# A product of r * ah in split precision in place of a native float32 product, in a recurrent recommender kernel

## The chip, the cores and the metric

The kernel runs on one core of a Trainium2 chip. The time is device microseconds from launch to end; lower is better. Three runs of the kernel before gave 534.31, 534.36 and 534.70 us.

## What is computed

For B = 512 users, a GRU with 128 hidden units reads T = 50 embeddings; the states are scored by a small attention network against a candidate; a second recurrence, whose update gate is scaled by that score, reads the states; a small dense network ends it. All in float32.

```python
def gru_step(h, x):                       # 50 steps
    r = sigmoid(i_r + h_r); z = sigmoid(i_z + h_z)
    n = tanh(i_n + r * h_n)
    return (1 - z) * n + z * h
def aug_step(h, xa):                      # 50 steps, x = state of the GRU, s = score
    x, s = xa
    cat = concatenate([x, h], axis=1)
    r = sigmoid(cat @ aug_Wr + aug_br)
    u = s * sigmoid(cat @ aug_Wu + aug_bu)
    h_hat = tanh(concatenate([r * h, x], axis=1) @ aug_Wh + aug_bh)
    return (1 - u) * h + u * h_hat
```

The change touches `r * h` of aug_step and its product with the first half of aug_Wh.

## The kernel before, in words

Everything is kept transposed: a state is one tile of 128 partitions (hidden units) by 512 columns (users), and one matrix product is one 128x128 weight against 512 columns. Eight PSUM banks of 128x512 hold the sums: ps_r, ps_z, ps_nx, ps_nh for the GRU, ps_a (reset gate), ps_au (update gate) and ps_x (candidate) for the second recurrence, ps_att for the attention.

Precision is made in two ways. A **native** product multiplies float32 by float32 in one matmul instruction, which the profile records as two. A **split** product (`exact`, L990 to 994) takes three matmuls in the type float32r: both operands are given as a rounded part (_hi) and a remainder (_lo), and hi*hi, lo*hi and hi*lo are summed in PSUM. The rounded part of a state is made on ScalarE by a copy into float32r, the remainder on VectorE by a subtraction: h_hi and h_lo (L448, L756) for the GRU's state h, ah_hi and ah_lo (L453, L762) for the second recurrence's state ah, x_hi on ScalarE and x_lo on GpSimd for the input (L427, L368). The weights are split once, at the start (L640 to 646), for the first SPLIT = 11 blocks; W_AHH, the block against r * ah, is number 11 and is not among them. Its product in a step, `aug_new_state` (L1079), is native.

Both recurrences run in one loop. Step t does step t of the GRU and step t - LAG (LAG = 5) of the second recurrence. Steps 0 to 7 are written out one by one as an opening (the second recurrence's product with W_AHH occurs in steps 6 and 7 of it); steps 8 to 49 follow one pattern, `steady_step`, in hardware loops of eight steps with a written-out end; steps 50 to 54 are `closing_step`, in which only the second recurrence is left, in two halves of 256 columns. Every fourth step (t % 4 = 0) also starts the attention of a group of four states, and the next step (t % 4 = 1) ends it.

The order of each engine is written by hand, and every engine works its list in order; semaphores tie the lists. In a steady step:

- TensorE (L1240): reset_state (the GRU's r from h, 3 passes; its third waits for h_lo), new_state 3, attention_3 in some steps, new_input 3, update_state 3, the attention products in some steps, aug_reset_input 3, aug_reset_state 3, aug_update_input 3, aug_update_state 3, attention_2 in some steps, reset_input of the next step 3, aug_new_input 3, **aug_new_state** (waits for rh), update_input of the next step 3.
- ScalarE (L551): r (L432), ah_hi, the score in some steps, x_hi, the gate z (L438), n (L443), the reset gate ps_a (L458), the update gate ps_au (L464), h_hi (L448), two parts of the attention in some steps, and the candidate's tanh, hhat (L469), which waits for ps_x.
- VectorE (L900): rhn (L717), ah_lo, n_pre (L725), zh (L731), in an attention step three operations of the first layer (first one att_v, L664), the share of n (L740), **rh** = reset gate * ah (L770), h (L749), scale of the update gate by the score (L699), h_lo (L756), keep (L777), the turn of x for t + 2 (L692), one operation of the attention in some steps, take (L787), which waits for hhat, and the new ah (L795). In a score step (t % 4 = 1) scale stands behind h_lo.
- GpSimd: four indirect gathers, the product hc of state and candidate, x_lo. SP: the transfers that turn x through DRAM and spread the scores.

rh is written on VectorE, and aug_new_state waits for it alone:

```python
pe.wait_ge(rh_ready, later(RING * i + k - LAG))
mm(ps_x[:], w[:, W_AHH, :], rh[:], start=False, stop=True).then_inc(ah_done, 1)
```

Of the kernel before, what the change touches and what calls it, by code (L numbers as in the profile page):

```python
# [21 lines left out]
B = 512  # L22
P = 128
# [7 lines left out]
LAG = 5  # L31
FIRST = LAG + 3
RING = 8
# [15 lines left out]
SPLIT = W_AHH  # L49
# [3 lines left out]
def recommender(nc, recent_idx, user_idx, cand_idx, user_emb, cand_emb, recent_emb,  # L53
                weights, small, att_w1, att_w2, att_w3, dnn_w2, dnn_w3, dnn_bias, out):
    fp32 = mybir.dt.float32
    fp32r = mybir.dt.float32r
    i32 = mybir.dt.int32
    ALU = mybir.AluOpType
    ACT = mybir.ActivationFunctionType

    with ExitStack() as ctx:
        def sb(name, shape, dt=fp32):
            return ctx.enter_context(nc.sbuf_tensor(name, shape, dt))
# [3 lines left out]


        w = sb("w", [P, WEIGHTS, P])
        w_hi = sb("w_hi", [P, SPLIT, P], fp32r)  # L70
        w_lo = sb("w_lo", [P, SPLIT, P], fp32r)
        sm = sb("sm", [P, SMALL])
        bias_r = sb("bias_r", [P, 1])
        bias_z = sb("bias_z", [P, 1])
# [45 lines left out]
        zn = sb("zn", [P, B])  # L120
# [16 lines left out]
        ar = sb("ar", [P, B])  # L137
        au = sb("au", [P, B])
        su = sb("su", [P, B])
        rh = sb("rh", [P, B])  # L140
        hhat = sb("hhat", [P, B])
        keep = sb("keep", [P, B])
        take = sb("take", [P, B])

        dy = sb("dy", [P, B])
        dn = sb("dn", [P, B])
# [14 lines left out]
        def bank(name):  # L161
# [3 lines left out]
        ps_x, ps_att, ps_au = bank("ps_x"), bank("ps_att"), bank("ps_au")  # L165
# [3 lines left out]
        fix_idx_loaded, input_w_loaded, rest_w_loaded = map(  # L169
            sem, ("fix_idx_loaded", "input_w_loaded", "rest_w_loaded"))  # L170
# [10 lines left out]
        setup_step, w_ready, bias_ready, gru_zeroed = map(  # L181
            sem, ("setup_step", "w_ready", "bias_ready", "gru_zeroed"))
# [12 lines left out]
        ar_done, au_done, ah_done = map(sem, ("ar_done", "au_done", "ah_done"))  # L195
        ar_ready, au_ready, hhat_ready = map(sem, ("ar_ready", "au_ready", "hhat_ready"))
        ah_hi_ready, ah_lo_ready = map(sem, ("ah_hi_ready", "ah_lo_ready"))
        rh_ready, su_ready, keep_ready, take_ready, ah_ready, constants_set = map(
            sem, ("rh_ready", "su_ready", "keep_ready", "take_ready", "ah_ready", "constants_set"))
        dnn1_done, dnn2_done, dnn3_done, dnn_step, var_ready, std_ready, y_ready, stored = map(  # L200
# [7 lines left out]
        def exists(i, k):  # L208

            return 0 <= RING * i + k < T if isinstance(i, int) else True  # L210
# [6 lines left out]
        def ends_group(i, k):  # L217

            return exists(i, k) and (k % G == G - 1 or (isinstance(i, int) and RING * i + k == T - 1))
# [16 lines left out]
        def homed(i, k):  # L236

            return exists(i, k) and not (isinstance(i, int) and RING * i + k == T - 1)
# [14 lines left out]
        def later(s, piece=1):  # L253

            return aug_count(s, piece) - 1
# [162 lines left out]
        def _(act):  # L418
# [26 lines left out]
            def round_h(i, k):  # L445

                act.wait_ge(h_ready, RING * i + k + 1)
                nc.scalar.activation(h_hi[:, k % RING, :], h[:, k % RING, :], ACT.Copy).then_inc(h_hi_ready, 1)  # L448
# [6 lines left out]
            def aug_reset(i, k):  # L455

                act.wait_ge(ar_done, later(RING * i + k - LAG))
                nc.scalar.activation(ps_a[:], ps_a[:], ACT.Sigmoid, bias=col(AUG_R)).then_inc(ar_ready, 1)  # L458

            def aug_update(i, k):  # L460

                gate = ps_au if homed(i, k) else au
                act.wait_ge(au_done, RING * i + k - LAG + 1)
                nc.scalar.activation(gate[:], ps_au[:], ACT.Sigmoid, bias=col(AUG_U)).then_inc(au_ready, 1)  # L464

            def aug_candidate(i, k, source):

                act.wait_ge(ah_done, aug_count(RING * i + k - LAG))
                nc.scalar.activation(hhat[:], source[:], ACT.Tanh, bias=col(AUG_H)).then_inc(hhat_ready, 1)  # L469
# [66 lines left out]
            aug_reset(0, 6)  # L536
            aug_update(0, 6)
            round_h(0, 6)
            aug_candidate(0, 6, ps_x)

            reset_gate(0, 7)
# [4 lines left out]
            aug_reset(0, 7)  # L546
            aug_update(0, 7)
            round_h(0, 7)
            aug_candidate(0, 7, ps_x)

            def steady_step(i, k):  # L551
                reset_gate(i, k)
                round_ah(i, k)
                if scores_later(i, k):
                    make_score(group(i, k - 2))
                if exists(i, k + 1):
                    split_x(i, k + 1)
                update_gate(i, k)
                candidate(i, k)
                aug_reset(i, k)  # L560
                aug_update(i, k)
                round_h(i, k)
                if ends_group(i, k - 1):
                    negative_parts(group(i, k - 1))
                aug_candidate(i, k, ps_x)
# [38 lines left out]
        def _(dve):  # L604
# [83 lines left out]
            def turn_x(i, k):  # L688

                dve.wait_ge(x_squared[k % SLOTS], 16 * (P // SQUARE) * ((RING // SLOTS) * i + k // SLOTS  # L690
                                                                       - (TURNED + SLOTS - 1 - k % SLOTS) // SLOTS + 1))
                nc.vector.transpose(x_t[:, k % 2, :], x_square[:, k % SLOTS, :]).then_inc(x_turned, 1)  # L692
# [19 lines left out]
            def reset_term(i, k):  # L712

                t = RING * i + k
                dve.wait_ge(nh_done, t)
                dve.wait_ge(r_ready, t + 1)
                nc.vector.scalar_tensor_tensor(out=rhn[:], in0=ps_nh[:], scalar=col(HH_N), in1=r[:],  # L717
                                               op0=ALU.add, op1=ALU.mult).then_inc(rhn_ready, 1)
# [46 lines left out]
            def aug_reset_term(i, k, cols=slice(0, B), p=1, gate=ps_a):  # L765
# [4 lines left out]
                nc.vector.tensor_tensor(rh[:, cols], gate[:, cols], ah[:, (k - LAG - 1) % 2, cols], ALU.mult)\  # L770
                    .then_inc(rh_ready, 1)

            def aug_keep(i, k, cols=slice(0, B)):

                scaled = ps_au if homed(i, k) else su
                dve.wait_ge(su_ready, RING * i + k - LAG + 1)
                nc.vector.scalar_tensor_tensor(out=keep[:, cols], in0=scaled[:, cols], scalar=1.0,  # L777
                                               in1=ah[:, (k - LAG - 1) % 2, cols],
                                               op0=ALU.subtract, op1=ALU.mult).then_inc(keep_ready, 1)

            def aug_take(i, k, cols=slice(0, B), p=1):

                s = RING * i + k - LAG
                scaled, taken = (ps_au, ps_au) if homed(i, k) else (su, take)
                dve.wait_ge(hhat_ready, aug_count(s, p))
                dve.wait_ge(keep_ready, later(s, p))
                nc.vector.tensor_tensor(taken[:, cols], scaled[:, cols], hhat[:, cols], ALU.mult).then_inc(take_ready, 1)  # L787

            def aug_state(i, k, cols=slice(0, B), p=1):

                s = RING * i + k - LAG
                taken = ps_au if homed(i, k) else take
                dve.wait_ge(keep_ready, later(s, p))
                dve.wait_ge(take_ready, later(s, p))
                nc.vector.tensor_tensor(ah[:, (k - LAG) % 2, cols], taken[:, cols], keep[:, cols], ALU.subtract)\  # L795
                    .then_inc(ah_ready, 1)
# [14 lines left out]
            for j in range(G):  # L811
                last = nc.vector.tensor_tensor(w1_c[:, j, :], w1[:, 1, :], w1[:, 2, :], ALU.subtract)
            last.then_inc(att_w_ready, 1)
            reset_term(0, 1)
            new_sum(0, 1)
            split_x(0, 2)
# [61 lines left out]
            scale(0, 6)  # L878
            state_rest(0, 6)
            aug_keep(0, 6)  # L880
            aug_take(0, 6)
            turn_x(0, 8)
            reset_term(0, 7)
# [8 lines left out]
            scale(0, 7)  # L892
            state_rest(0, 7)
            aug_keep(0, 7)
            turn_x(0, 9)
            aug_take(0, 7)
            product(0, 5)
# [2 lines left out]
            def steady_step(i, k):  # L900
                reset_term(i, k)
                aug_state_rest(i, k)
                new_sum(i, k)
                old_share(i, k)
                if ends_group(i, k - 1):
                    first_sum(group(i, k - 1))
                    first_output(group(i, k - 1))
                new_share(i, k)
                aug_reset_term(i, k)
                state(i, k)  # L910
                if not starts_group(i, k - LAG):
                    scale(i, k)
                state_rest(i, k)
                if starts_group(i, k - LAG):
                    scale(i, k)
                aug_keep(i, k)
                if exists(i, k + 2):
                    turn_x(i, k + 2)
                if ends_group(i, k - 1):
                    second_output(group(i, k - 1))  # L920
                aug_take(i, k)
                aug_state(i, k)
# [58 lines left out]
        def _(pe):  # L981
# [96 lines left out]

            def aug_new_state(i, k):  # L1079

                pe.wait_ge(rh_ready, later(RING * i + k - LAG))
                mm(ps_x[:], w[:, W_AHH, :], rh[:], start=False, stop=True).then_inc(ah_done, 1)  # L1082

            def attention_states(i, k):

# [135 lines left out]
            aug_update_state(0, 6)  # L1221
            reset_input(0, 7)
            update_input(0, 7)
            pe.wait_ge(rest_w_loaded, 16)
            aug_new_state(0, 6)

            reset_state(0, 7)
# [180 lines left out]
```

## Time and profile before

| | |
|---|---|
| median of 3 runs | 534.36 us (534.31 to 534.70) |
| profiled execution | 532.02 us |
| its span (first to last instruction) | 530.1 us |
| granted TensorE clock, mean | 0.999 of full |
| TensorE busy | 510.6 us, 96%, 2129 matmul records |
| VectorE busy | 465.7 us, 88% |
| ScalarE busy | 310.7 us, 59% |
| GpSimd busy | 319.2 us, 60% |

Busy time is the sum of the instructions' times on an engine; waits aren't in it. Matmuls overlap in the timeline (a pass is drawn longer than its distance to the next), so the distance between the starts of two passes in the chain of waits tells what one costs. The same holds to a lesser degree on VectorE and ScalarE: an operation is drawn 0.6 to 0.7 us long, and the next may start some 0.1 us before it ends.

### The profile page before, as it was taken

How to read it: one execution, taken by the hardware profiler on the slowest of the kernel's cores; microseconds unless marked ns; L12 is line 12 of the kernel's file. 1: busy time of each engine (PE TensorE's matmuls, PEld its weight loads, DVE VectorE, ACT ScalarE, POOL GpSimd, SP SyncE). 2: the span in 40 equal slices, each digit the busy share in tenths (PEclk: the TensorE clock that was granted, in tenths of full speed). 3: DMA queues.
4: the chain of work that ended last, by engine and by line, in shares of the span. 5: the costliest groups of instructions: out<-in, count | busy, mean ns of one | idle time of the engine just before them, and what ended most of it. 6: DMA issues, size and time to landing. Idle time of an engine off the chain costs nothing.

```text
span 530.1 us, 7231 instructions
## 1 busy us (share of the span) xinstructions
PE 510.6 (96%) x2129; PEld 347.5 (66%) x2129; DVE 465.7 (88%) x775; ACT 310.7 (59%) x503; POOL 319.2 (60%) x311
## 2 busy tenths in 40 slices
PE   3899999999999999999999999999999999999987
PEld 1454766766766766766766767767766767756674
DVE  5479899899999998998998998998998998998565
ACT  1455666666666566566656656665656656664453
POOL 6777776775775775776676666666766763511000
PEclk9999999999999999999999999999999999999999
DMA  5423773763853743753744655655436535302100
GB/s 119 52 56 46 168 137 68 158 103 64 167 96 77 167 84 96 139 88 111 121 95 124 114 79 136 108 95 135 93 90 145 90 86 130 40 2 80 41 0 1
DMA packets 126625, 50.36 MB, mean 95 GB/s; under 512 B 94678, under 2 KB 116567, under 8 KB 126604
## 3 DMA queue, kind: packets, MB, share of 16 engines
q1 hardware_dynamic: 119948, 36.47, 30.0%
q0 software_dynamic: 6656, 13.64, 17.2%
q8 instruction: 9, 0.15, 0.1%
q14 instruction: 12, 0.10, 0.1%
HBM read 38.97 MB, written 11.12 MB: 94 GB/s over the span
## 4 chain that ended last, share of the span: by engine, by line
PE 83%; DVE 8%; ACT 3%; issue 3%; DMA 2%; POOL 1%; DVEq 0%; ACTq 0%
PE ps_x L1082 6%; PE ps_z L992 4%; PE ps_z L994 4%; PE ps_z L993 4%; PE ps_au L993 4%; PE ps_au L992 4%; PE ps_au L994 4%; PE ps_a L1061 3%; PE ps_a L1058 2%; PE ps_nx L992 2%; PE ps_a L992 2%; PE ps_att L1104 2%; PE ps_att L1089 2%; PE ps_att L1100 2%; PE ps_r L992 2%
## 5 line engine op out<-in xcount | busy, mean ns | idle before, releaser
L353 POOL DMA_INDIRECT rows<-recent_emb,idx_now x152 | 148.8, 979 | 35.1 <-issue 27.6
L368 POOL TENSOR_TENSOR x_lo<-x_t,x_hi 128x512 fp32r<-128x512 f32 x42 | 54.4, 1294 | 71.8 <-ACT x_hi L427 71.8
L376 POOL TENSOR_TENSOR hc<-h,cand_t 128x512 f32<-128x512 f32 x44 | 57.7, 1311 | 39.3 <-DVE h_lo L756 38.0
L353 POOL DMA_INDIRECT rows<-recent_emb,idx_all x48 | 47.5, 990 | 15.9 <-issue 13.6
L453 ACT ACTIVATE ah_hi<-ah 128x512 fp32r<-128x512 f32 x44 | 27.8, 633 | 48.6 <-DVE ah L795 48.5
L432 ACT ACTIVATE r<-ps_r,bias_r 128x512 f32<-128x512 f32 x50 | 34.4, 688 | 34.6 <-PE ps_r L1034 29.4
L756 DVE TENSOR_TENSOR h_lo<-h,h_hi 128x512 fp32r<-128x512 f32 x50 | 35.0, 701 | 13.5 <-ACT h_hi L448 13.5
L448 ACT ACTIVATE h_hi<-h 128x512 fp32r<-128x512 f32 x50 | 31.5, 630 | 25.3 <-DVE h L749 24.4
L1082 PE MATMUL ps_x<-rh,w 128*128 128x512 f32 x88 | 44.9, 591 | 0.0
L443 ACT ACTIVATE n<-n_pre,sm 128x512 f32<-128x512 f32 x50 | 36.0, 720 | 12.2 <-DVE n_pre L725 12.2
L469 ACT ACTIVATE hhat<-ps_x,sm 128x512 f32<-128x512 f32 x44 | 30.3, 688 | 15.8 <-PE ps_x L1082 15.8
L464 ACT ACTIVATE ps_au<-ps_au,sm 128x512 f32<-128x512 f32 x44 | 29.1, 662 | 17.1 <-PE ps_au L994 15.7
L717 DVE SCALAR_TENSOR_TENSOR rhn<-ps_nh,sm,r 128x512 f32<-128x512 f32 x49 | 36.4, 743 | 2.4 <-ACT r L432 2.1
L992 PE MATMUL ps_z<-x_hi,w_hi 128*128 128x512 f32 x49 | 36.7, 748 | 0.3 <-DVE h L749 0.2
L740 DVE SCALAR_TENSOR_TENSOR ps_z<-ps_z,n 128x512 f32<-128x512 f32 x45 | 31.3, 696 | 5.4 <-ACT n L443 4.1
L458 ACT ACTIVATE ps_a<-ps_a,sm 128x512 f32<-128x512 f32 x44 | 28.7, 651 | 12.1 <-PE ps_a L1061 12.0
L731 DVE TENSOR_TENSOR zh<-ps_z,h 128x512 f32<-128x512 f32 x45 | 30.8, 684 | 3.7 <-ACT ps_z L438 3.7
L725 DVE TENSOR_TENSOR n_pre<-ps_nx,rhn 128x512 f32<-128x512 f32 x49 | 33.5, 685 | 0.5
L795 DVE TENSOR_TENSOR ah<-ps_au,keep 128x512 f32<-128x512 f32 x43 | 29.7, 691 | 4.3
L762 DVE TENSOR_TENSOR ah_lo<-ah,ah_hi 128x512 fp32r<-128x512 f32 x44 | 30.5, 693 | 1.6
L749 DVE TENSOR_TENSOR h<-zh,ps_z 128x512 f32<-128x512 f32 x45 | 30.5, 677 | 0.3
L699 DVE TENSOR_TENSOR ps_au<-ps_au,score_all 128x512 f32<-128x512 f32 x44 | 30.4, 690 | 0.0
(254 smaller groups left out, 1420.4 us busy)
## 6 DMA issues: line engine op xcount, KB each, us to landing
score_all<-score_dram SPq DMA_DIRECT2D x50, 256.0 KB, 3.9
x_dram<-rows SPq DMA_DIRECT2D x42, 256.0 KB
x_square<-x_dram SPq DMA_DIRECT2D x168, 64.0 KB, 2.4
rows<-recent_emb,idx_now POOLq DMA_INDIRECT x152, 3.6
rows<-recent_emb,idx_all POOLq DMA_INDIRECT x48, 3.4
w<-weights SPq DMA_DIRECT2D x1, 512.0 KB, 4.1
w<-weights SPq DMA_DIRECT2D x1, 256.0 KB, 3.9
score_dram<-score SPq DMA_DIRECT2D x13, 8.0 KB
```

The costliest lines, as they stand in the source:

```text
L353: nc.gpsimd.indirect_dma_start(rows[:, k % RING, c, :], None, recent_emb, bass.IndirectOffsetOnAxis(ap=indices[:, c:c + 1], axis=0))\
L368: nc.gpsimd.tensor_tensor(x_lo[:, k % 2, :], x_t[:, k % 2, :], x_hi[:, k % 2, :].bitcast(fp32), ALU.subtract).then_inc(x_lo_ready, 1)
L376: nc.gpsimd.tensor_tensor(hc[:, k % G, :], h[:, k % RING, :], cand_t[:], ALU.mult).then_inc(hc_ready, 1)
L432: nc.scalar.activation(r[:], ps_r[:], ACT.Sigmoid, bias=bias_r[:]).then_inc(r_ready, 1)
L443: nc.scalar.activation(n[:], n_pre[:], ACT.Tanh, bias=col(IH_N)).then_inc(n_ready, 1)
L717: nc.vector.scalar_tensor_tensor(out=rhn[:], in0=ps_nh[:], scalar=col(HH_N), in1=r[:], op0=ALU.add, op1=ALU.mult).then_inc(rhn_ready, 1)
L725: nc.vector.tensor_tensor(n_pre[:], ps_nx[:], rhn[:], ALU.add).then_inc(n_pre_ready, 1)
L756: nc.vector.tensor_tensor(h_lo[:, k % RING, :], h[:, k % RING, :], h_hi[:, k % RING, :].bitcast(fp32), ALU.subtract).then_inc(h_lo_ready, 1)
L992: mm(ps[:, cols], w_hi[:, block_, :], hi[:, cols], start=start, stop=False)
L993: mm(ps[:, cols], w_lo[:, block_, :], hi[:, cols], start=False, stop=False)
L994: return mm(ps[:, cols], w_hi[:, block_, :], lo[:, cols], start=False, stop=stop)
L1082: mm(ps_x[:], w[:, W_AHH, :], rh[:], start=False, stop=True).then_inc(ah_done, 1)
```

## The change

W_AHH is split like the other weights: w_hi and w_lo grow by one block, and VectorE makes both parts of it at the start (a copy and a subtraction, placed ahead of the GRU's step 1). In the opening steps 6 and 7 and in every steady step ScalarE makes rh_hi behind round_h, VectorE makes rh_lo behind aug_keep, and TensorE does three passes, of which the first waits for rh_hi and the third for rh_lo. TensorE's wait for the last weights before the product of step 6 becomes a wait for their split. The tile `take` goes; the closing steps use `zn` for it, and keep the native product.

```diff
-        w_hi = sb("w_hi", [P, SPLIT, P], fp32r)
-        w_lo = sb("w_lo", [P, SPLIT, P], fp32r)
+        w_hi = sb("w_hi", [P, SPLIT + 1, P], fp32r)
+        w_lo = sb("w_lo", [P, SPLIT + 1, P], fp32r)
...
+        rh_hi = sb("rh_hi", [P, B], fp32r)
+        rh_lo = sb("rh_lo", [P, B], fp32r)
...
-        take = sb("take", [P, B])
...
+            def round_rh(i, k):
+
+                act.wait_ge(rh_ready, RING * i + k - LAG)
+                nc.scalar.activation(rh_hi[:], rh[:], ACT.Copy).then_inc(rh_hi_ready, 1)
+
...
             round_h(0, 6)
+            round_rh(0, 6)
             aug_candidate(0, 6, ps_x)
...
                 round_h(i, k)
+                round_rh(i, k)
                 if ends_group(i, k - 1):
                     negative_parts(group(i, k - 1))
                 aug_candidate(i, k, ps_x)
...
+            def aug_reset_rest(i, k):
+
+                dve.wait_ge(rh_hi_ready, RING * i + k - LAG)
+                nc.vector.tensor_tensor(rh_lo[:], rh[:], rh_hi[:].bitcast(fp32), ALU.subtract).then_inc(rh_lo_ready, 1)
+
...
-                scaled, taken = (ps_au, ps_au) if homed(i, k) else (su, take)
+                scaled, taken = (ps_au, ps_au) if homed(i, k) else (su, zn)
...
+            dve.wait_ge(rest_w_loaded, 16)
+            nc.vector.tensor_copy(w_hi[:, W_AHH, :], w[:, W_AHH, :]).then_inc(setup_step, 1)
+            dve.wait_ge(setup_step, 3)
+            nc.vector.tensor_tensor(w_lo[:, W_AHH, :], w[:, W_AHH, :], w_hi[:, W_AHH, :].bitcast(fp32),
+                                    ALU.subtract).then_inc(last_w_ready, 1)
             reset_term(0, 1)
...
                 aug_keep(i, k)
+                aug_reset_rest(i, k)
                 if exists(i, k + 2):
                     turn_x(i, k + 2)
...
             def aug_new_state(i, k):
 
-                pe.wait_ge(rh_ready, later(RING * i + k - LAG))
-                mm(ps_x[:], w[:, W_AHH, :], rh[:], start=False, stop=True).then_inc(ah_done, 1)
+                s = RING * i + k - LAG
+                pe.wait_ge(rh_hi_ready, s)
+                mm(ps_x[:], w_hi[:, W_AHH, :], rh_hi[:], start=False, stop=False)
+                mm(ps_x[:], w_lo[:, W_AHH, :], rh_hi[:], start=False, stop=False)
+                pe.wait_ge(rh_lo_ready, s)
+                mm(ps_x[:], w_hi[:, W_AHH, :], rh_lo[:], start=False, stop=True).then_inc(ah_done, 1)
...
-            pe.wait_ge(rest_w_loaded, 16)
+            pe.wait_ge(last_w_ready, 1)
             aug_new_state(0, 6)
```

## Rows read from the trace of the kernel before

**Rows 1.** The page: busy time and share of each engine; the chain that ended last.

```profile
PE 510.6 (96%) x2129; PEld 347.5 (66%) x2129; DVE 465.7 (88%) x775; ACT 310.7 (59%) x503; POOL 319.2 (60%) x311
...
PE 83%; DVE 8%; ACT 3%; issue 3%; DMA 2%; POOL 1%; DVEq 0%; ACTq 0%
```

**Rows 2.** Stretches by engine: us, then busy time and instructions of each, clock, DMA.

```profile
core 0: us, PE busy (x) PEld busy (x) DVE busy (x) ACT busy (x) POOL busy (x), PEclk, DMA share, GB/s
...
221.87:260.53 38.66, 38.63 (x162) 26.72 (x161) 35.92 (x57) 24.25 (x40) 26.24 (x26) 1.00 0.55 109
...
490.00:518.00 28.00, 26.12 (x129) 19.77 (x127) 17.61 (x47) 13.79 (x26) 0.00 (x0) 1.00 0.06 20
```

**Rows 3.** Chain of waits, 221 to 261: start us, us, engine, tile, line.

```profile
221.87 0.23 PE ps_r L1031
...
222.33 0.23 PE ps_r L1034
...
225.81 0.48 PE ps_a L1061
...
229.04 0.86 PE ps_x L1082 x2
...
230.60 0.23 PE ps_r L1031
...
235.20 0.43 PE ps_a L992
...
241.95 0.23 PE ps_r L1031
...
245.86 0.23 PE ps_a L992
...
251.53 0.23 PE ps_r L1031
...
260.53 0.23 PE ps_r L1031
```

**Rows 4.** Timeline of VectorE and ScalarE around the product (start us, us).

```profile
227.75 0.68 DVE L770 TENSOR_TENSOR rh<-ps_a,ah 128x512 f32<-128x512 f32 x1
...
222.60 0.69 ACT L432 ACTIVATE r<-ps_r,bias_r 128x512 f32<-128x512 f32 x1 [0.70 <-PE ps_r L1034]
...
229.06 0.63 ACT L448 ACTIVATE h_hi<-h 128x512 fp32r<-128x512 f32 x1 [0.69 <-DVE h L749]
```

**Rows 5.** Groups by line, TensorE: the product of rh.

```profile
L1082 PE MATMUL ps_x<-rh,w 128*128 128x512 f32 x88 | 44.9, 591 | 0.0
```

**Rows 6.** Timeline of VectorE, plain step at 221.87.

```profile
224.27 0.74 DVE L717 SCALAR_TENSOR_TENSOR rhn<-ps_nh,sm,r 128x512 f32<-128x512 f32 x1
...
225.05 0.69 DVE L762 TENSOR_TENSOR ah_lo<-ah,ah_hi 128x512 fp32r<-128x512 f32 x1
...
230.40 0.68 DVE L777 SCALAR_TENSOR_TENSOR keep<-ps_au,ah 128x512 f32<-128x512 f32 x1
...
231.00 0.70 DVE L692 STREAM_TRANSPOSE x_t<-x_square 128x512 f32<-128x512 f32 x1
```

**Rows 7.** Timeline of VectorE, attention step at 230.60.

```profile
235.59 0.68 DVE L664 TENSOR_TENSOR att_v<-ps_att,att_c 128x512 f32<-128x512 f32 x1
...
240.93 0.69 DVE L777 SCALAR_TENSOR_TENSOR keep<-ps_au,ah 128x512 f32<-128x512 f32 x1
```

**Rows 8.** Timeline of VectorE and ScalarE, score step at 241.95.

```profile
246.74 0.69 DVE L731 TENSOR_TENSOR zh<-ps_z,h 128x512 f32<-128x512 f32 x1 [0.33 <-ACT ps_z L438]
...
251.58 0.69 DVE L777 SCALAR_TENSOR_TENSOR keep<-ps_au,ah 128x512 f32<-128x512 f32 x1
...
246.09 0.62 ACT L438 ACTIVATE ps_z<-ps_z,bias_z 128x512 f32<-128x512 f32 x1
```

**Rows 9.** Timeline of VectorE at the start.

```profile
6.37 0.56 DVE L645 TENSOR_TENSOR w_lo<-w,w_hi 128x384 fp32r<-128x384 f32 x1
...
22.05 0.75 DVE L717 SCALAR_TENSOR_TENSOR rhn<-ps_nh,sm,r 128x512 f32<-128x512 f32 x1 [1.53 <-ACT r L432]
```

More of the change, by code:

```diff
@@ L197, in recommender @@
         ah_hi_ready, ah_lo_ready = map(sem, ("ah_hi_ready", "ah_lo_ready"))
+        rh_hi_ready, rh_lo_ready, last_w_ready = map(sem, ("rh_hi_ready", "rh_lo_ready", "last_w_ready"))
         rh_ready, su_ready, keep_ready, take_ready, ah_ready, constants_set = map(
@@ L548, in _ @@
             round_h(0, 7)
+            round_rh(0, 7)
             aug_candidate(0, 7, ps_x)
@@ L791, in aug_state @@
                 s = RING * i + k - LAG
-                taken = ps_au if homed(i, k) else take
+                taken = ps_au if homed(i, k) else zn
                 dve.wait_ge(keep_ready, later(s, p))
@@ L880, in _ @@
             aug_keep(0, 6)
+            aug_reset_rest(0, 6)
             aug_take(0, 6)
@@ L894, in _ @@
             aug_keep(0, 7)
+            aug_reset_rest(0, 7)
             turn_x(0, 9)
```

## Prediction

> **What bounds the kernel now.** I read four views in this order. The busy shares first: TensorE is busy for 96% of the span, VectorE for 88%, and the chain that ended last lies on TensorE for 83% [rows 1]. So TensorE looks like the bound, with VectorE close behind. The stretches next: the four steps from 221.87 to 260.53 (38.66 us) hold 38.63 us of TensorE and 35.92 us of VectorE at a granted clock of 1.00 [rows 2]. Neither engine has much to give: VectorE has 2.7 us in four steps.
>
> The chain of waits then gives the steps themselves. A step begins with the first pass of reset_state (L1031): 221.87, 230.60, 241.95, 251.53, 260.53 [rows 3], so four steps take 8.73, 11.35, 9.58 and 9.00 us. 11.35 is the step that also starts a group's attention (t % 4 = 0, the attention step), 9.58 the one after it (t % 4 = 1, the score step), the other two are plain. From t = 8 to 49 there are 11 attention steps, 11 score steps and 10 of each plain one. In the same view a pass of the split products takes 0.23 us and the native product of rh takes 0.86 us [rows 3].
>
> Last the timeline around that product, because this is where the change puts two new links. In the plain step that begins at 221.87, rh is ready at 227.75 + 0.68 = 228.43 and the native product starts at 229.04 [rows 3, 4]: TensorE comes there 0.6 us after its operand, and so never waits. Behind it in TensorE's queue stand update_input (3 passes) and then the next step's reset_state, from which the whole recurrence of the GRU goes on.
>
> **What the change removes and adds.** It removes one native product per step, 44 of them (88 records, two to a product [rows 5]), and adds three passes for each: 0.86 - 3 x 0.23 = 0.17 us less of TensorE's time per step, 7.5 us in all.
>
> It adds on ScalarE a rounding rh_hi per step, queued behind round_h. The nearest row is h_hi, 128x512 from SBUF to fp32r, 0.63 us [rows 4]. ScalarE is 59% busy [rows 1], so the time itself is covered; the position is not. h_hi ends at 229.06 + 0.63 = 229.69, and the next copy on ScalarE ends some 0.5 us behind it (two in a row overlap by 0.1), at 230.2: 1.2 us after TensorE wants it at 229.04.
>
> It adds on VectorE a remainder rh_lo per step, queued behind aug_keep. The nearest row is ah_lo, the same kind of subtraction into fp32r: 0.69 us, of which its successor sees 0.60 (keep starts at 230.40, the next operation at 231.00) [rows 6]. In that step rh_lo would have begun at 231.00 and ended at 231.69, and the third pass needs it at 229.04 + 0.46 = 229.50. So the third pass comes some 2.2 us too late by the old times. VectorE's place decides, not ScalarE's: keep's slot ends 0.8 us after rh_hi is ready. The wait stands in TensorE's own queue, so update_input and the next reset_state wait too, although their operands are there. Nothing covers it.
>
> **The sum by steps.** I follow the loop from one reset_state to the next, with S for its start, in each kind of step.
>
> Plain step: reset_state's three passes end at S + 0.69 (222.33 + 0.23 - 221.87) [rows 3]; ScalarE's r starts 0.04 later, at 222.60, and takes 0.69 [rows 4], so S + 1.42; I give the handover to VectorE 0.04 again, so rhn starts at S + 1.46. (Before, rhn started at 224.27 = S + 2.40 [rows 6], since VectorE was late; now TensorE is the late one.) From rhn to keep VectorE takes 230.40 - 224.27 = 6.13, and keep's slot is 0.60 [rows 6]: rh_lo starts at S + 8.19 and ends at S + 8.88. A pass that waited for VectorE ends 0.55 after its operand: ah_lo ends at 225.05 + 0.69 = 225.74, and its pass at 225.81 + 0.48 = 226.29 [rows 3, 6]. So the product ends at S + 9.43, and update_input's three passes at S + 10.12. That is 1.12 more than 9.00 and 1.39 more than 8.73.
>
> Attention step: first_sum needs the attention products, which end where the next piece begins, 235.20 = S + 4.60 [rows 3]. VectorE, no longer late, takes it at S + 4.64 instead of 4.99. From first_sum to keep it takes 240.93 - 235.59 = 5.34 [rows 7]; rh_lo starts at S + 10.58, and 0.69 + 0.55 + 0.69 later the step ends: 12.51, which is 1.16 more than 11.35.
>
> Score step: the z gate's passes end at 245.86 = S + 3.91 [rows 3]; ScalarE takes 0.62 [rows 8] and two handovers 0.1, so old_share (zh) starts at S + 4.63. From zh to keep VectorE takes 251.58 - 246.74 = 4.84 [rows 8]; with 0.60 + 0.69 + 0.55 + 0.69 the step ends at 12.00, which is 2.42 more than 9.58. It is the dearest because TensorE's attention_3 and its late z gate stood here in the shadow of the other work, and now stand in the loop.
>
> Sum: 11 x 1.16 + 11 x 2.42 + 10 x 1.12 + 10 x 1.39 = 64.5 us. The opening steps 6 and 7 have the same two links; at the mean of the others (1.5) they add 3. The split of W_AHH at the start costs nothing: on 128x384 the subtraction took 0.56 us, so the two operations on 128x128 take at most 1.2, and VectorE idles 1.53 us ahead of rhn at 22.05 [rows 9]; their weights were asked for with the others long before. Without that cover they would cost up to 1.2 us. The wait last_w_ready on TensorE comes 40 us later and is free, zn in place of take is used only in the closing steps and has no other user there, and the closing steps keep the native product. Total: +67.5 us.
>
> The profiled execution took 532.0 us (span 530.1 and 1.9 around it), so it goes to 599.5. The median of the runs is 534.4, 2.3 more; the forecast stands against that one: 602.
>
> The unknown terms: a rounding or a subtraction of rh itself is in no row, but both have neighbours of the same form and size, and I take those. The pass behind a wait costs 0.55 here; were it a normal pass of 0.23 right behind its operand, each step would be 0.3 shorter, 13 us in all (589). The other way, the new operations can meet others at places where the old order had none (rh_hi stands ahead of negative_parts and the tanh); I bound that by another 0.3 per step, 615.
>
> **Rivals.**
>
> Faster, TensorE's time decides. It is 96% busy and its work shrinks by 7.5 us: 527. Its point: rh_hi must be ready before TensorE comes to it, 229.04 in the step shown, and rh_lo 0.46 later. Rows 4 and 6 put them 1.2 and 2.2 us past that, and the queues are in order. Chance 0.03.
> The Trainium skill, Perfetto Trace Analysis, Identifying the Most-Contended Engine, says to take the engine of highest occupancy as the one to work on first; by that rule this change would pay, and it would give this rival's time.
>
> VectorE's load alone. If the waits on TensorE were taken back elsewhere, what is left is 44 more slots of 0.60 on an engine that is 88% busy: +26, 561. For it: VectorE goes back to back through most of a step. Against it: that needs other TensorE work between the product and reset_state, and there is only update_input, behind the wait. Chance 0.08.
>
> TensorE's clock falls. It will idle some 2 us in every step. By the rows that is no reason: between 490 and 518 it is busy for 26.12 of 28 us and through longer gaps the granted clock is still 1.00 [rows 2], the upper of the two levels, 2.4 GHz. At 1.2 GHz passes would double, 36 x 0.46 = 16.5 us per step and over 800 us in all. Chance 0.02.
> The Trainium skill, TensorE: Matmul & The Clock Gate, A second HAM failure mode, tells of a kernel whose short idles between groups of matmuls made the clock go up and down; no run here shows that so far.
>
> The change is worth nothing either way (the split and the native product end alike): 0.01; nothing in the rows speaks for it.
>
> **How the numbers follow.** The forecast case has 0.86, its own range is 589 to 615. 0.2% (1.1 us) is about what a measurement of this kernel can tell from no change; all cases but the first and the last rival lie far above it. The range for 8 in 10 is a little wider on both sides, 582 to 618, for the error in following a loop. Faster 0.03, same 0.01, slower 0.96.
>
> **What would show it.** Right: a wait of TensorE's weight load for rh_lo in all 44 steps, with the one for rh_hi 1.3 to 2.6 us in each (the step's time less its passes), some 80 us in all; TensorE's busy share down to 84% or so (510.6 - 7.5 us of 597.7); plain steps of 10.1 us, attention steps of 12.5, score steps of 12.0; rhn directly behind r with no ah in between; granted clock 1.00. The waits of x_lo and hc on POOL grow and cost nothing. Wrong: plain steps of 9.3 to 9.6 us with VectorE without gaps (the second rival), passes of 0.46 us (the third), no wait at the product (the first).

## Result and the profile after

The changed kernel takes **659.9 us** (median of 4 runs, 657.5 to 662.3) beside 534.3 us for the kernel before: a ratio of 1.237 (95% interval 1.234 to 1.240). The forecast was 602 us, 582 to 618: right in direction, far too small. Of the loss of 126 us it had 67.5.

The page of the changed kernel: its span, busy times, the granted clock of TensorE in 40 slices, the chain that ended last by engine and line, and three groups of instructions.

```profile
span 660.4 us, 7409 instructions
...
PE 550.3 (83%) x2173; PEld 373.6 (57%) x2173; DVE 533.2 (81%) x821; ACT 339.0 (51%) x547; POOL 332.2 (50%) x311
...
PEclk9999998898898898989989899899989889999898
...
PE 35%; DVE 33%; issue 13%; ACT 8%; POOL 6%; DMA 3%; DVEq 0%; SPq 0%; ACTq 0%
...
DVE rh_lo L786 7%; POOL rows L355 5%; DVE keep L792 5%; PE ps_x L1109 3%; DVE h_lo L766 3%; ACT h_hi L450 3%; DVE h L759 3%; DVE rhn L727 2%; DVE n_pre L735 2%; PE ps_z L1017 2%; PE ps_z L1016 2%; DVE ps_au L709 2%; PE ps_z L1015 2%; ACT n 
...
L1109 PE MATMUL ps_x<-rh_lo,w_hi 128*128 128x512 f32 x44 | 22.9, 520 | 64.7 <-DVE rh_lo L786 64.7
...
L786 DVE TENSOR_TENSOR rh_lo<-rh,rh_hi 128x512 fp32r<-128x512 f32 x44 | 52.7, 1199 | 0.0
...
L772 DVE TENSOR_TENSOR ah_lo<-ah,ah_hi 128x512 fp32r<-128x512 f32 x44 | 43.6, 990 | 0.0
```

Beside the 96% and 88% of before [rows 1] TensorE is now busy for 83% and VectorE for 81%: both engines wait more, so a loop between them has grown. The chain, formerly 83% on TensorE, now changes hands all the time, and the line with the largest share in it is new: rh_lo. TensorE's passes waited 64.7 us for it. A wait for rh_lo in all 44 steps and a lower busy share of TensorE were forecast. Three things were not. rh_lo takes 1199 ns on the mean and not 690. ah_lo, an old instruction, went from 0.69 us [rows 6] to 990 ns. And the clock, once 9 in every slice, has an 8 in 16 of them; its mean is 0.947.

The forecast's steps can still be found, where neither of the two happened. This is a plain step late in the run (t = 46), first TensorE's rows, then VectorE's (start us, us):

```profile
562.93 0.39 PE L1054 MATMUL ps_r<-h_hi,w_hi 128*128 128x512 f32 x1
...
572.02 0.50 PE L1109 MATMUL ps_x<-rh_lo,w_hi 128*128 128x512 f32 x1 [0.74 <-DVE rh_lo L786]
...
573.05 0.39 PE L1054 MATMUL ps_r<-h_hi,w_hi 128*128 128x512 f32 x1
...
564.62 0.75 DVE L727 SCALAR_TENSOR_TENSOR rhn<-ps_nh,sm,r 128x512 f32<-128x512 f32 x1
...
571.29 0.68 DVE L786 TENSOR_TENSOR rh_lo<-rh,rh_hi 128x512 fp32r<-128x512 f32 x1
```

From one reset_state to the next it is 573.05 - 562.93 = 10.12 us, the forecast to the hundredth. rhn starts 1.69 us after reset_state in this view, rh_lo 6.67 later (forecast 6.73), and the product's last pass 0.73 after rh_lo starts. (In the kernel before the timeline draws reset_state 0.16 us earlier than the chain of waits, from which the forecast took its S + 1.46, so 1.69 here stands beside 1.62.) Two undisturbed score steps took 11.98 and 11.99 us (forecast 12.00).

Part of this agreement is luck. The chain that ended last doesn't run through reset_state in this step, and the forecast's sign "rhn directly behind r with no ah in between" did not come. From the last pass of the product before (561.89) it goes through the tanh, take and the new ah to rhn, and r is done beside it. First three lines of the chain, then r in the timeline:

```profile
562.43 0.70 ACT hhat L476
...
563.15 0.71 DVE ps_au L802
...
563.96 0.61 DVE ah L810
...
563.82 0.69 ACT L434 ACTIVATE r<-ps_r,bias_r 128x512 f32<-128x512 f32 x1 [0.70 <-PE ps_r L1057]
```

r ends at 564.51, ah at 564.65 as drawn, rhn starts at 564.62. So two loops start from the product's last pass and meet at rhn within some 0.1 us: the forecast's, through update_input, reset_state and r, and one through the tanh, take and ah, which the forecast didn't follow. It got the plain step right because they tie.

The next step differs in one thing. VectorE, then GpSimd, then TensorE:

```profile
580.21 0.69 DVE L766 TENSOR_TENSOR h_lo<-h,h_hi 128x512 fp32r<-128x512 f32 x1
...
581.42 1.38 DVE L786 TENSOR_TENSOR rh_lo<-rh,rh_hi 128x512 fp32r<-128x512 f32 x1
...
580.99 1.27 POOL L378 TENSOR_TENSOR hc<-h,cand_t 128x512 f32<-128x512 f32 x1 [3.64 <-DVE h_lo L766]
...
582.86 0.50 PE L1109 MATMUL ps_x<-rh_lo,w_hi 128*128 128x512 f32 x1 [1.44 <-DVE rh_lo L786]
...
583.90 0.39 PE L1054 MATMUL ps_r<-h_hi,w_hi 128*128 128x512 f32 x1
```

hc runs on GpSimd until 580.99 + 1.27 = 582.26. rh_lo, put to the engine at 581.42, ends at 582.80, 0.54 after it: it stood still until hc was done and then ran. The step took 583.90 - 573.05 = 10.85, so the 0.7 us that rh_lo took longer went straight into it. In the trace 30 of the 44 rh_lo look like this. The other 14 are the two of the opening, the plain one above, and the 11 of the score steps, where scale stands between h_lo and keep and hc is over by then. The pairing is no accident: GpSimd's hc waits for h_lo (L378), and rh_lo is the second operation behind h_lo. The Trainium skill, SBUF — State Buffer, SBUF: two separate sides, says that VectorE and GpSimd share one pair of ports and that a VectorE operation with two SBUF inputs and a GpSimd operation that reads SBUF exclude each other for a whole instruction. The trace agrees: rh_lo reads rh and rh_hi, both in SBUF, and stood still for hc. scale and keep, which read a PSUM tile, don't: in the score step with hc from 307.92 to 309.19 they started at 308.00 and 308.73 and took 0.70 and 0.69 us, their usual length.

The clock, in three stretches (us, then busy time and instructions of each engine, PEclk third from the end):

```profile
300.00:311.00 11.00, 8.70 (x34) 5.57 (x34) 8.60 (x13) 6.41 (x11) 6.41 (x6) 1.00 0.61 129
...
311.00:314.40 3.40, 3.40 (x10) 2.62 (x9) 1.55 (x3) 1.88 (x4) 0.00 (x0) 0.51 0.57 123
...
314.40:335.00 20.60, 15.85 (x66) 11.59 (x65) 18.88 (x26) 10.58 (x18) 13.85 (x13) 1.00 0.41 73
```

Between 311.0 and 314.4 the granted clock is 0.51, that is the lower level of 1.2 GHz for nearly all of it, and on both sides 2.4 GHz. Ahead of it lies a score step, in which TensorE stood 0.53 us for rh_hi and 1.76 us for rh_lo. What the passes do there, and what follows on VectorE and GpSimd:

```profile
310.11 0.50 PE L1109 MATMUL ps_x<-rh_lo,w_hi 128*128 128x512 f32 x1 [1.76 <-DVE rh_lo L786]
...
311.77 0.63 PE L1055 MATMUL ps_r<-h_hi,w_lo 128*128 128x512 f32 x1
...
312.20 0.63 PE L1057 MATMUL ps_r<-h_lo,w_hi 128*128 128x512 f32 x1
...
314.24 0.75 DVE L727 SCALAR_TENSOR_TENSOR rhn<-ps_nh,sm,r 128x512 f32<-128x512 f32 x1 [1.38 <-PE ps_nh L1017]
...
314.91 1.60 DVE L772 TENSOR_TENSOR ah_lo<-ah,ah_hi 128x512 fp32r<-128x512 f32 x1
...
314.67 1.29 POOL L370 TENSOR_TENSOR x_lo<-x_t,x_hi 128x512 fp32r<-128x512 f32 x1 [4.35 <-ACT x_hi L429]
```

Passes come 0.43 us apart (311.77 to 312.20) in place of 0.23, and they are reset_state and new_state, the first link of the loop. rhn is late by that, and so ah_lo, which in the kernel before started ahead of GpSimd's x_lo, starts behind it (314.91 against 314.67) and is blocked: x_lo until 315.96, ah_lo until 316.51. 14 of the 44 ah_lo take 1.59 us or more, and right ahead of each of the 14 lies such a stretch of slow passes. A clock fall costs its passes and in these cases a second blocked operation.

So the excess has two suspects, the blocked operations and the clock, and one question: does the clock fall on its own or because of the blocking?

### The profile page after: what moved, and what is told of

It is laid out like the page before. It is cut to its first block, busy times and chain, and to the rows that moved or that the text cites. A ratio compares the mean times of both kernels' runs of the same rounds, so it can differ in the third digit from the quotient of the medians.

```text
span 660.4 us, 7409 instructions
## 1 busy us (share of the span) xinstructions
PE 550.3 (83%) x2173; PEld 373.6 (57%) x2173; DVE 533.2 (81%) x821; ACT 339.0 (51%) x547; POOL 332.2 (50%) x311
## 4 chain that ended last, share of the span: by engine, by line
PE 35%; DVE 33%; issue 13%; ACT 8%; POOL 6%; DMA 3%; DVEq 0%; SPq 0%; ACTq 0%
DVE rh_lo L786 7%; POOL rows L355 5%; DVE keep L792 5%; PE ps_x L1109 3%; DVE h_lo L766 3%; ACT h_hi L450 3%; DVE h L759 3%; DVE rhn L727 2%; DVE n_pre L735 2%; PE ps_z L1017 2%; PE ps_z L1016 2%; DVE ps_au L709 2%; PE ps_z L1015 2%; ACT n L445 2%; PE ps_att L1131 2%
## 5 line engine op out<-in xcount | busy, mean ns | idle before, releaser
L355 POOL DMA_INDIRECT rows<-recent_emb,idx_now x152 | 161.2, 1060 | 35.0 <-issue 25.3
L378 POOL TENSOR_TENSOR hc<-h,cand_t 128x512 f32<-128x512 f32 x44 | 56.4, 1281 | 64.7 <-DVE h_lo L766 64.2
L1109 PE MATMUL ps_x<-rh_lo,w_hi 128*128 128x512 f32 x44 | 22.9, 520 | 64.7 <-DVE rh_lo L786 64.7
L1109 PEld LDWEIGHTS ps_x<-rh_lo,w_hi 128*128 128x128 f32 x44 | 8.4, 190 | 83.9 <-DVE rh_lo L786 83.9
L786 DVE TENSOR_TENSOR rh_lo<-rh,rh_hi 128x512 fp32r<-128x512 f32 x44 | 52.7, 1199 | 0.0
L802 DVE TENSOR_TENSOR ps_au<-ps_au,hhat 128x512 f32<-128x512 f32 x43 | 30.1, 699 | 24.6 <-ACT hhat L476 24.0
L766 DVE TENSOR_TENSOR h_lo<-h,h_hi 128x512 fp32r<-128x512 f32 x50 | 34.5, 692 | 11.7 <-ACT h_hi L450 11.1
L772 DVE TENSOR_TENSOR ah_lo<-ah,ah_hi 128x512 fp32r<-128x512 f32 x44 | 43.6, 990 | 0.0
L1106 PE MATMUL ps_x<-rh_hi,w_hi 128*128 128x512 f32 x44 | 22.1, 501 | 25.5 <-ACT rh_hi L465 25.3
L440 ACT ACTIVATE ps_z<-ps_z,bias_z 128x512 f32<-128x512 f32 x45 | 29.7, 661 | 22.5 <-PE ps_z L1017 21.9
```

Of the source, the lines that this page charges most:

```text
L355: nc.gpsimd.indirect_dma_start(rows[:, k % RING, c, :], None, recent_emb, bass.IndirectOffsetOnAxis(ap=indices[:, c:c + 1], axis=0))\
L378: nc.gpsimd.tensor_tensor(hc[:, k % G, :], h[:, k % RING, :], cand_t[:], ALU.mult).then_inc(hc_ready, 1)
L766: nc.vector.tensor_tensor(h_lo[:, k % RING, :], h[:, k % RING, :], h_hi[:, k % RING, :].bitcast(fp32), ALU.subtract).then_inc(h_lo_ready, 1)
L772: nc.vector.tensor_tensor(ah_lo[:], ah[:, (k - 1 - LAG) % 2, :], ah_hi[:].bitcast(fp32), ALU.subtract).then_inc(ah_lo_ready, 1)
L786: nc.vector.tensor_tensor(rh_lo[:], rh[:], rh_hi[:].bitcast(fp32), ALU.subtract).then_inc(rh_lo_ready, 1)
L1109: mm(ps_x[:], w_hi[:, W_AHH, :], rh_lo[:], start=False, stop=True).then_inc(ah_done, 1)
```

## The experiments

**Three edits on the changed kernel.** The first fills TensorE's waits with passes whose weight is zero (w_zero, made once by VectorE at the start); they add zero to ps_x, so the sum is the same. These passes are called fillers.

```diff
+            def fill(k, times):
+                for _ in range(times):
+                    mm(ps_x[:], w_zero[:], h_hi[:, (k - LAG) % RING, :], start=False, stop=False)
...
+                fill(k, 2 if k % G == 0 else 3)
                 pe.wait_ge(rh_hi_ready, s)
...
                 mm(ps_x[:], w_lo[:, W_AHH, :], rh_hi[:], start=False, stop=False)
+                fill(k, 2 if k % G == 0 else 6 if k % G == 1 else 3)
                 pe.wait_ge(rh_lo_ready, s)
```

> Passes with a weight of zeros fill TensorE's waits for rh_hi and rh_lo (4 in an attention step, 9 in a score step, 6 in a plain one); nothing else is changed. Theory (the step arithmetic of the prediction, 602, plus VectorE's rh_lo blocked by GpSimd's hc in three steps of four, some 24 us, plus a TensorE clock that falls because of the waits, some 34 us): the clock stays at 0.99 or more, rh_lo still takes 1.4 us in three steps of four, the time is 622 to 632. Rival 1 (the clock explains all of the excess and the long rh_lo costs nothing): 602. Rival 2 (the excess comes from the blocked operations, the clock costs nothing on the path): 650 to 660.

Measured: **624.7 us**, ratio 1.174 (1.171 to 1.176). Busy time, clock and the two groups:

```profile
PE 576.4 (93%) x2448; PEld 404.5 (65%) x2448; DVE 523.7 (84%) x822; ACT 341.2 (55%) x547; POOL 328.9 (53%) x311
...
PEclk9999999999999999999999999999999999999999
...
L787 DVE TENSOR_TENSOR rh_lo<-rh,rh_hi 128x512 fp32r<-128x512 f32 x44 | 54.5, 1239 | 0.0
...
L773 DVE TENSOR_TENSOR ah_lo<-ah,ah_hi 128x512 fp32r<-128x512 f32 x44 | 30.4, 692 | 0.1
```

The clock is at 9 throughout (mean 1.000), ah_lo is back at 692 ns with nothing done about it, and rh_lo is still at 1239. Rival 1 and rival 2 both fall: the clock, with the ah_lo that its falls had blocked, is worth 35 us, and the long rh_lo has a price of its own. 30 of the 44 are still long.

The second edit keeps GpSimd from running beside VectorE's subtractions (the gated kernel, without fillers):

```diff
                 pool.wait_ge(x_hi_ready, RING * i + k)
+                pool.wait_ge(ah_lo_ready, RING * i + k - 1 - LAG)
...
                 pool.wait_ge(h_lo_ready, RING * i + k + 1)
+                if k >= RING and k % G == 0:
+                    pool.wait_ge(o2_ready, group(i, k - 1) + 1)
+                elif k >= RING - 1:
+                    pool.wait_ge(rh_lo_ready, RING * i + k - LAG)
```

> GpSimd's hc waits for rh_lo (in attention steps for att_o2), and its x_lo for ah_lo, so that neither runs beside a VectorE subtraction of two SBUF tiles; no fillers. Theory: rh_lo and ah_lo take 0.69 us everywhere; TensorE still waits some 1.9 us in a plain step, and the clock either still falls (625 to 640) or no longer does (602). The second outcome would be rival 2: the clock falls only where blocked operations make the waits longer. Rival 1 (the long rh_lo costs nothing): 655 or more.

Measured: **603.4 us**, ratio 1.134 (1.131 to 1.137).

```profile
PE 522.4 (87%) x2173; PEld 355.0 (59%) x2173; DVE 499.4 (83%) x821; ACT 341.0 (57%) x547; POOL 323.1 (54%) x311
...
PEclk9999999999999999999999999999999999998998
...
L791 DVE TENSOR_TENSOR rh_lo<-rh,rh_hi 128x512 fp32r<-128x512 f32 x44 | 29.9, 680 | 0.0
...
PEld ps_x L1114 <- DVE rh_lo L791: 61.3, 44, 2.3
```

rh_lo takes 680 ns, all 44 of them. The clock's mean is 0.990, without any filler: waits added on an engine that isn't the bound gave back 55 us (1.2371 - 1.1338, times 534.3). TensorE's weight loads still wait 61.3 us for rh_lo. So the clock fell with what the blocking added to the waits, as the second outcome had it; whether the length of the waits or the blocking itself counts is asked further down.

Both edits:

> Both edits together. Theory: clock 0.99 or more, rh_lo and ah_lo at 0.69 us, and the steps of the prediction: plain 10.1, attention 12.5, score 12.0 us; 598 to 606. A rival by which the wait itself costs more than the loop says gives more than 610, one by which it costs less gives under 590.

Measured: **600.3 us**, ratio 1.128 (1.126 to 1.130).

```profile
PE 575.1 (96%) x2448; PEld 404.3 (68%) x2448; DVE 499.8 (84%) x822; ACT 341.2 (57%) x547; POOL 324.0 (54%) x311
...
PEclk9999999999999999999999999999999999999999
...
L792 DVE TENSOR_TENSOR rh_lo<-rh,rh_hi 128x512 fp32r<-128x512 f32 x44 | 29.9, 680 | 0.0
```

This is the kernel that the prediction had priced, at 602: 600.3, and its plain steps took 10.12 to 10.17 us, its score steps 11.97 to 12.33 and its attention steps 12.3 (forecast 12.5) but for the first, 13.6. VectorE's 84% and TensorE's 96% (52.7 us more than in the gated kernel without fillers) show how little a busy share tells.

**The operations without the wait.** TensorE multiplies natively and waits for rh alone; rounding, remainder and the split weight are made for nothing.

```diff
-                pe.wait_ge(rh_hi_ready, s)
-                mm(ps_x[:], w_hi[:, W_AHH, :], rh_hi[:], start=False, stop=False)
-                mm(ps_x[:], w_lo[:, W_AHH, :], rh_hi[:], start=False, stop=False)
-                pe.wait_ge(rh_lo_ready, s)
-                mm(ps_x[:], w_hi[:, W_AHH, :], rh_lo[:], start=False, stop=True).then_inc(ah_done, 1)
+                pe.wait_ge(rh_ready, RING * i + k - LAG)
+                mm(ps_x[:], w[:, W_AHH, :], rh[:], start=False, stop=True).then_inc(ah_done, 1)
```

> Rounding, remainder and the split of the weight stay, but TensorE multiplies natively and waits for rh alone. Theory: VectorE's extra slot of 0.60 us per step in its own loop, some 2.4 us in four steps, 559, and if rh_lo is blocked by hc here too up to 0.7 more in three steps of four, 583 at most; the clock stays at 1.00. Rival (the operations and not the wait in TensorE's queue make the loss): over 620.

Measured: **582.8 us**, ratio 1.095 (1.093 to 1.098), clock 1.00. VectorE and GpSimd in one step of it:

```profile
306.54 1.47 DVE L786 TENSOR_TENSOR rh_lo<-rh,rh_hi 128x512 fp32r<-128x512 f32 x1
...
306.17 1.29 POOL L378 TENSOR_TENSOR hc<-h,cand_t 128x512 f32<-128x512 f32 x1 [1.93 <-DVE h_lo L766]
```

hc ends at 307.46 and rh_lo at 308.01: blocked here too, as 39 of the 44 are. With GpSimd held back as above:

> The kernel with only the operations added and the native product kept, and GpSimd's hc and x_lo held back as in the gated run. Theory: the 24 us by which it stood above VectorE's slots go: rh_lo at 0.69 us, 556 to 562. Rival (the load of the new operations itself, not the blocking, made them): 575 to 583 again.

Measured: **557.8 us**, ratio 1.047 (1.045 to 1.049). The 25 us are gone, and what is left, 26 us, comes to 44 slots of 0.60, the second rival's price. That agreement is of the sum only. In the profiled execution plain steps are 0.6 and 0.9 us longer than before and attention and score steps 0.3, and 4.1 us arise ahead of t = 8, most of them in step 7, which takes 13.1 us against 8.8 without the waits on GpSimd. Even so, with no blocking and no wait of TensorE for the new parts, the added operations alone already make the change a loss.

**TensorE's gain alone.** The kernel before, with three passes on operands that are ready in place of the native product. It leaves out the product with rh.

```diff
-                mm(ps_x[:], w[:, W_AHH, :], rh[:], start=False, stop=True).then_inc(ah_done, 1)
+                exact(ps_x, W_AHX, ah_hi[:], ah_lo[:], False, True).then_inc(ah_done, 1)
```

> The kernel before with the native product of rh replaced by three passes on operands that are long ready (the pair ah_hi and ah_lo and a split weight): the gain on TensorE alone, with no new operation and no new wait. It leaves out the product with rh. If TensorE's 96% are the bound, 44 x 0.17 = 7.5 us go: 525. If VectorE's list and the GRU's loop set the plain steps as well, little or nothing goes: 530 to 533.

Measured: **532.4 us** beside 532.1, ratio 1.0006 (0.9986 to 1.0025): no difference.

```profile
PE 506.0 (96%) x2173; PEld 354.9 (67%) x2173; DVE 465.7 (88%) x775; ACT 310.0 (59%) x503; POOL 318.9 (60%) x311
...
PE 42%; DVE 29%; issue 13%; ACT 12%; DMA 2%; POOL 1%; DVEq 0%; ACTq 0%
```

TensorE is busy for 4.6 us less (510.6 before [rows 1]) and still for 96% of the span. The passes' shorter work, 7.5 us by the forecast's working, brings nothing at all, even with no new operation and no new wait. The chain that ended last was on TensorE for 83% before [rows 1] and is now for 42%, with 29% on VectorE: another loop of about the same length stood right behind TensorE's.

**Does the clock fall with the length of the wait?** The gated kernel without fillers, with the subtraction done twice:

```diff
+                nc.vector.tensor_tensor(zn[:], rh[:], rh_hi[:].bitcast(fp32), ALU.subtract)
                 nc.vector.tensor_tensor(rh_lo[:], rh[:], rh_hi[:].bitcast(fp32), ALU.subtract).then_inc(rh_lo_ready, 1)
```

> The gated kernel without fillers, with the subtraction done twice on VectorE (the first result is thrown away), so that TensorE waits 0.6 us longer in each step with nothing blocked. Steps alone: 603 + 44 x 0.60 = 630. Theory A (the clock falls with the length of TensorE's waits, whatever makes them): the clock comes down to about 0.95 as in the changed kernel, and the time to 650 or more. Theory B (the falls need the blocked operations): clock 0.99, 628 to 634.

Measured: **651.8 us**, ratio 1.224 (1.222 to 1.226), clock 0.955.

```profile
PE 543.6 (84%) x2173; PEld 371.6 (57%) x2173; DVE 527.3 (81%) x865; ACT 339.9 (52%) x547; POOL 320.0 (49%) x311
...
PEclk9999888998989998989999999989999989899899
...
L792 DVE TENSOR_TENSOR rh_lo<-rh,rh_hi 128x512 fp32r<-128x512 f32 x44 | 30.1, 685 | 0.0
...
PEld ps_x L1115 <- DVE rh_lo L792: 87.7, 44, 2.7
```

Nothing is blocked (685 ns), the wait for rh_lo has grown from 61.3 to 87.7 us, and the clock goes down as in the changed kernel. Theory A holds: in these runs the clock falls with how long TensorE stands, whatever makes it stand. They don't separate the single wait from the sum of a step. 0.6 us more per step did what the blocking had done, 26 us by the slots (plain steps without a fall take 10.7 to 10.8 us, against 10.15 in the gated kernel) and 22 more by the clock.

**Moving the new link.** rh_lo ahead of keep, with gates and fillers:

```diff
-                aug_keep(i, k)
-                aug_reset_rest(i, k)
+                aug_reset_rest(i, k)
+                aug_keep(i, k)
```

> Fillers and gates as before, and in the steady steps rh_lo stands ahead of keep on VectorE instead of behind it. Theory (VectorE's position of rh_lo sets the end of TensorE's wait): the wait ends one slot of 0.60 earlier, 42 x 0.6 = 25 us less than 600: 573 to 578. Rival (ScalarE's rh_hi, ready only 0.8 us before rh_lo's old place, or another loop takes over): 585 or more.

Measured: **587.4 us**, ratio 1.103 (1.101 to 1.105), outside what the theory said and where the rival had it. The chain of waits in a plain step shows why:

```profile
329.78 0.69 PE ps_x L1112 x3
...
330.48 0.40 PE ps_x L1119
...
330.88 0.24 PE ps_x L1120
...
331.12 0.69 PE ps_x L1112 x3
```

It runs through the fillers (L1112) without a gap: they had been cut to a wait that was now 0.6 us shorter, so the fillers had become the bound. Without them:

> rh_lo ahead of keep and GpSimd held back, as in e6_early, but without the fillers: in e6_early the chain runs through them without a gap (331.12 + 0.69, then the third pass), so they were 0.2 to 0.3 us too many per step. Theory (VectorE's position of rh_lo sets the step): plain steps of 9.5 us and 603 - 42 x 0.6 = 578, down to 572; the shorter waits leave the clock at 0.99 or more. Rival (another loop, through the tanh, take and ah, takes over at the steps of e6_early): 585 or more.

Measured: **576.3 us**, ratio 1.078 (1.073 to 1.082), clock 0.991 in the profiled execution (0.988 to 1.000 in the four), plain steps from 9.53 us. The theory holds once the fillers are out of the way: VectorE's place of rh_lo sets the step. Last, TensorE does update_input before the product:

```diff
-                aug_new_state(i, k)
                 if exists(i, k + 1):
                     update_input(i, k + 1)
+                aug_new_state(i, k)
```

> As e11_early_free, and TensorE does update_input of the next step ahead of the product, so that its three passes (0.69 us) lie in the wait instead of behind it. Theory: the loop through reset_state gets shorter by up to 0.69 where it leads (attention steps), but the one through the tanh, take and ah stays in plain steps: 562 to 572, above the kernel before in any case, since VectorE's extra slot alone made 558. Rival (both loops pass through the end of update_input): 28 us less than e11_early_free.

Measured: **567.8 us**, ratio 1.065 (1.062 to 1.068), clock 1.000. The attention steps go down from 11.7 to 11.2 and more, the plain ones stay at 9.5: two loops, as expected. In plain steps update_input behind the wait costs nothing, since the loop through the tanh, take and ah is there as long. It is the best order found for the split product, 92 us better than the change as made, and still 6.5% slower than the kernel before. No version beat that one.

## Why the prediction was wrong

The parts, by ratios times 534.3 us:

| part | forecast | measured | by |
|---|---|---|---|
| the loop through the wait for rh_lo | +67.5 | +68.3 | both edits against before (1.1279) |
| of it VectorE's slots alone | +26 | +25 | operations only, gated (1.0467) |
| rh_lo blocked by hc | 0 | +24.5 | fillers alone less both (1.1738 - 1.1279) |
| TensorE's clock, with the ah_lo that its falls blocked | 0 | +34 | the change less fillers alone (1.2371 - 1.1738) |
| TensorE's shorter work | -7.5, hidden | 0 | three passes on ready operands (1.0006) |

How the excess splits into blocking and clock depends on the order in which they are taken away: the waits on GpSimd alone gave back 55 us, and the fillers then 3 more, because with the blocking gone the clock hardly fell.

**What held.** VectorE's place in its list, not ScalarE's, sets the end of the wait (27 us came back, 603.4 to 576.3, when rh_lo moved up by one slot); the steps of 10.12 and 12.0 us, with 12.3 for the 12.5 of the attention step; the sum (span of the kernel with both edits 598.2 against 530.1, 68.1 us for a forecast 67.5), in which the shorter attention steps and an opening that is 4.2 us longer in place of 3 make up for each other; that the shorter work of TensorE pays nothing. That update_input and reset_state stand behind the wait held for the attention and score steps; in the plain ones the loop through the tanh, take and ah, which the forecast left out, is as long, and that it got them right is luck. The sign of some 80 us of waits of TensorE's weight loads was too low: 97 us in the gated kernel (61.3 for rh_lo, 35.5 for rh_hi), 126 in the changed one.

The first rival is refuted by the run with three passes: TensorE at 96% was not what the steps hung on alone. The prediction gave only half of the rule that stood beside it. The Trainium skill, Perfetto Trace Analysis, Identifying the Most-Contended Engine, takes the engine of highest occupancy, but says that the busy share of matmuls is no good measure for TensorE, and to judge its headroom by the busy share of the weight loads. That is 66% here, below VectorE's 88% [rows 1], so the rule points at VectorE, to which the change adds work, and the runs agree: the added operations alone cost 26 us.

**The first step that failed** is "The nearest row is ah_lo, the same kind of subtraction into fp32r: 0.69 us". It measured 1.20 us on the mean, since 30 of the 44 stood still until hc was over. The row was the right one for an operation that runs by itself. What the step didn't ask is what GpSimd does at 231.00, and the trace of before had the answer in the plain step that I followed: hc ran from 230.56 for 1.30 us. It also had the price, in the operations of VectorE that read only SBUF and start while hc runs. GpSimd, then VectorE, in the kernel before, for two of them:

```profile
241.16 1.31 POOL L376 TENSOR_TENSOR hc<-h,cand_t 128x512 f32<-128x512 f32 x1 [1.93 <-DVE h_lo L756]
...
242.16 0.86 DVE L678 SCALAR_TENSOR_TENSOR att_o<-att_n,att_na,att_p 128x512 f32<-128x512 f32 x1
...
482.74 1.67 POOL L376 TENSOR_TENSOR hc<-h,cand_t 128x512 f32<-128x512 f32 x1 [8.63 <-DVE h_lo L756]
...
483.30 1.66 DVE L777 SCALAR_TENSOR_TENSOR keep<-su,ah 128x512 f32<-128x512 f32 x1
```

hc ends at 242.47 and att_o at 243.02, 0.55 after it; 0.86 us in place of the 0.72 that the same line takes on the mean in the gated kernel. Far plainer is step 49, where keep reads su, in SBUF, in place of ps_au, in PSUM: it ends at 484.96, again 0.55 after hc, and took 1.66 us, against 0.68 [rows 6]. The allowance of 0.3 us per step for "others at places where the old order had none" named the wrong neighbours and was less than half of the 0.7 that it took in three steps of four.

**The second step that failed** is the third rival, held at 0.02 because the clock was 1.00 from 490 to 518 "through longer gaps". There TensorE stood for 1.88 us in 28 [rows 2], while the forecast itself gave it some 2 us in every step of 10 to 12. And the gaps there were not longer: there are four, of 0.41 to 0.62 us, this one among them:

```profile
507.43 0.70 PE L1298 MATMUL ps_a<-ah,w 128*128 128x256 f32 x2 [0.44 <-DVE ah L795]
```

In the changed kernel TensorE waited 1.76 us for rh_lo in the score step shown. The row that was to exclude the fall came from a stretch with a third of the idle share and shorter gaps, and was no bound. Its price was wrong as well: I had the lower level for the whole run (over 800 us), while it was granted in pieces, the mean 0.947 being worth 0.053 x 660.4 = 35 us of full-speed time, and 34 us were measured. The Trainium skill, TensorE: Matmul & The Clock Gate, A second HAM failure mode, tells of a clock that goes up and down when TensorE idles shortly between groups of matmuls. The runs agree, with a mean of 0.947 and 0.955 where TensorE stood longest and 0.99 or more in the profiled executions of all others.

The two failures aren't independent. With the blocking gone the clock stayed at 0.990 with no fillers, at 603.4 us for a forecast 602. The first error left the waits 0.7 us too short in three steps of four, and the longer waits brought the clock down.

## What to carry to other kernels

Before a VectorE operation with two SBUF inputs is priced by a row of its like, lay its new place over GpSimd's timeline: a GpSimd operation that reads SBUF there adds most of its remaining time (0.7 of 0.84 us in the step shown), and a wait that lets GpSimd start just behind can be worth more than the gain that the change was made for. A split that takes an operand through two more engines puts their queues in the loop; look where TensorE would stand, what is queued behind, and which other loops start from the same product, not at its busy share. When a wait on TensorE is forecast, compare it with a stretch in which TensorE stands as long and as often, and reckon with the clock as a second charge that comes in pieces.

## What the runs showed that I had not expected

The charge for a wait isn't linear. One slot of 0.6 us more per step is 26 us by itself and cost 48 in the run (603.4 to 651.8), the rest by the clock, while the 1.9 us of idle per plain step of the gated kernel (10.15 us less 36 passes of 0.23) left it at 0.990. A clock fall also moved VectorE against GpSimd, so that ah_lo, never blocked in the kernel before, took 990 ns on the mean; with the clock held up it was at 692 again with no other edit.
